# A graph network's last layer: counts adjacency kept in SBUF as bytes, its dense product spread over the third gather pass

### What is the reference?

```python
def rgcn(h, src, dst, rel, w_rel, root, bias):          # layer 2 holds two of these
    sums = segment_sum(h[src], dst * 10 + rel, N * 10)
    mean = (sums / max(cnt, 1)).reshape(N, 10, 128)
    return einsum('nrd,rdo->no', mean, w_rel) + h @ root + bias
h = relu(layernorm(x)); x = x + einsum('rni,rio->no', segment_sum(h[src] * weight, type8 * N + dst), W)
h = relu(layernorm(x)); x = x + h + alpha * (segment_sum(h[src] * weight, dst) / deg @ W.T + b)
h = relu(layernorm(x)); x = x + rgcn(relu(rgcn(h, ...)), ...)          # edge type: argmax of 10 logits
h = relu(layernorm(x)); out = segment_sum(h[src], dst) / deg @ W_rel.T + b_rel + h @ W_root.T
x = x + out / max(norm(out), 1e-12)
```

### What was edited?

In pass 2, ScalarE now writes the counts of a group into an SBUF array of bytes (25 blocks of source nodes, all 3125 destinations) in place of a buffer that is stored to DRAM; no counts are stored or loaded any more. An edge group's first column, which the group before may have begun, gets that group's share by a matmul with one more one-hot (`c_oh`) in place of a copy of the earlier column. Pass 4 is gone. As soon as a block of nodes leaves pass 3, its features are split into three bf16 parts; while the next block's groups run, ScalarE widens the block's bytes to bf16 in seven chunks, TensorE multiplies each by the three parts, and VectorE adds the result to sums for all destinations (`sums4`, in the place of `hb`). The product with the root weights is made per block too. After the last gather come the last two blocks, then the relation weights, the norms and the output for all nodes.

```diff
     tables = [nc.dram_tensor(f"node_table{i}", [N, F], F32).ap() for i in range(2)]
-    adj = [nc.dram_tensor("adjacency_weights", [P, NB, ND], F32).ap(),
-           nc.dram_tensor("adjacency_counts", [P, NB, ND], BF16).ap()]
...
+        counts8 = carve(NB * NA // 4, U8).rearrange("p (b n) -> p b n", n=NA)
+        col_counts = col[0]
+        a_oh_c = slots(carve(OHRING * GT * NB * WIN // 2, BF16), NB * WIN)
+        lo_oh_c = slots(carve(RING * GT * P // 2, BF16), P)
...
+        arow = carve(-(-N // 2), BF16)
+        parts = carve(2 * 3 * F // 2, BF16).rearrange("p (a s f) -> p a s f", a=2, f=F)
+        h4 = carve(F)
...
+        sums4 = hb[:].rearrange("p b f -> p (b f)")
...
+        def sp_pass2(sp):
+            with sp.Fori(0, NFULL) as b:
+                sp_store_block(sp, 2, b)
+            sp_store_block(sp, 2, NFULL)
...
+        def sp_leave(sp):
+            for c in range(NC):
+                b0, b1 = c * SLOTS, min((c + 1) * SLOTS, NB)
+                sp.wait_ge(x_done, c + 1)
+                if b1 * P <= N:
+                    sp.dma_start(out[b0 * P:b1 * P, :].rearrange("(b p) f -> p b f", p=P),
+                                 x[:, b0:b1, :]).then_inc(out_sem, 16)
+                else:
+                    sp.dma_start(out[b0 * P:N, :], x[0:NREST, b0, :]).then_inc(out_sem, 16)
+            sp.wait_ge(out_sem, 16 * NC)
...
-            sp_gather_pass(sp, 2)
-
-            sp.wait_ge(flushed, 16 * 2 * ITER)
-            sp_load_chunk(sp, 4, 0, True)
+            sp_pass2(sp)
             sp_weights(sp, 3)
-            sp_weights(sp, 4)
-            sp_dense_pass(sp, 4)
-            sp.wait_ge(out_sem, 16 * NB)
+            sp_last_weights(sp)
+            sp_leave(sp)
...
                 else:
-                    if k == 2:
-
-                        pool.wait_ge(flushed, 16 * ITER)
-                        pool.memset(abuf_w[:, 0:NB * CAP], 0.0).then_inc(pool_prep, 1)
                     pool.wait_ge(stored, 16 * NB * gi)
...
             ai = BUILDS[k]
             act.wait_ge(adj_done, g + (OHRING + ai * NG + 1))
             act.sem_inc(act_go, 1)
-            act.activation(abufs[ai][:, :, parity, bass.ds(place, WIN)],
-                           bank[2 + u % BANKS][:, 0:NB * WIN].rearrange("p (b n) -> p b n", n=WIN),
+            to = abuf[:, :, parity, bass.ds(place, WIN)] if k == 0 else counts8[:, :, bass.ds(place, WIN)]
+            act.activation(to, bank[2 + u % BANKS][:, 0:NB * WIN].rearrange("p (b n) -> p b n", n=WIN),
                            ACT.Copy).then_inc(placed, 1)
...
+        def act_row(act, b, c):
+
+            m, w = rows(b), min(CHUNK, N - c * CHUNK)
+            row = arow_last if isinstance(b, int) and b == NFULL else arow
+            if row is arow:
+                if not isinstance(b, int) or b:
+                    act.wait_ge(part_done, b * NC + (c + 1 - NC))
+                    act.sem_inc(act_go, 1)
+            act.activation(row[0:m, c * CHUNK:c * CHUNK + w],
+                           counts8[0:m, bass.ds(b, 1), c * CHUNK:c * CHUNK + w][:, 0, :],
+                           ACT.Copy).then_inc(arow_ready, 1)
+
+        def act_root4(act, b):
+            m = rows(b)
+            act.wait_ge(h4_T, b + 2)
+            act.activation(hT4[:, 0:m], bank[4][:, F:F + m], ACT.Copy).then_inc(hT4_ready, 1)
+
...
+                    if u >= 2 and u % 2 == 0:
+                        act_row(act, j, u // 2 - 1)
+                    stage_turn(BODY * j + HEAD, u)
+
+            for u in range(HEAD):
+                stage_turn(0, u)
+            body(0)
+            with act.Fori(1, NB - 2) as j:
+                body(j)
...
+                lo, a = ((lo_oh_w[:, s, :], a_oh_w[:, s, :]) if k == 0 else
+                         (lo_oh_c[:, u * GT + j, :], a_oh_c[:, s, :]))
+                last = pe.matmul(pa, lo, a, start=(j == 0), stop=(j == GT - 1 and carry is None))
+            if carry is not None and k == 0:
 
                 before = parity if u % RING else 1 - parity
                 pe.wait_ge(placed, g + (ai * NG + BANKS))
-                last = pe.matmul(pa.rearrange("p (b n) -> p b n", n=WIN)[:, :, 0:1],
-                                 ident_h[:, :] if ai else ident[:, :],
-                                 abufs[ai][:, :, before, bass.ds(carry, 1)], start=False, stop=True)
+                last = pe.matmul(first, ident[:, :], abuf[:, :, before, bass.ds(carry, 1)],
+                                 start=False, stop=True)
+            elif carry is not None:
+
+                s = (u * GT - 1) % (RING * GT)
+                last = pe.matmul(first, lo_oh_c[:, s, :], c_oh[:, u // HALF, u % HALF, :].unsqueeze(2),
+                                 start=False, stop=True)
             last.then_inc(adj_done, 1)
...
                     if b is not None:
                         pe_finish(pe, k, b, first_turn + u)
+                        if k == 3 and not isinstance(b, int):
+                            pe_share(pe, b - 1, first_turn + u)
                     pe_group(pe, k, g + u, u, ring_no, parity, carries[u])
 
...
+        def pe_part(pe, b, c):
+
+            m, w = rows(b), min(CHUNK, N - c * CHUNK)
+            row = arow_last if isinstance(b, int) and b == NFULL else arow
+            side = b % 2 if isinstance(b, int) and b >= NB - 2 else 0
+            pe.wait_ge(arow_ready, b * NC + (c + 1))
+            pe.wait_ge(split_ready, b + 2)
+            pe.wait_ge(part_added, b * NC + (c + (c == 0)))
+            for s in range(3):
+                last = pe.matmul(bank[2 + c % 2][:, 0:w], parts[0:m, side, s, :], row[0:m, c * CHUNK:c * CHUNK + w],
+                                 start=(s == 0), stop=(s == 2))
+            last.then_inc(part_done, 1)
+
+        def pe_turn_root4(pe, b, turned):
+
+            m = rows(b)
+            pe.wait_ge(h_done, b + (3 * NB + 2))
+            pe.wait_ge(hT_ready, turned + (ROOTS[3] * NB + 2))
+            if isinstance(b, int) and b >= NB - 2:
+                pe.wait_ge(root4_added, b + 1)
+            pe.transpose(bank[4][:, F:F + m], h4[0:m, :], ident[0:m, 0:m]).then_inc(h4_T, 1)
+
+        def pe_root4(pe, b):
+            m = rows(b)
+            pe.wait_ge(wload[4], 16 * 3)
+            pe.wait_ge(hT4_ready, b + 1)
+            pe.matmul(bank[4][0:m, 2 * F:3 * F], hT4[:, 0:m], root4, start=True, stop=True).then_inc(root4_done, 1)
+
+        def pe_share(pe, b, u):
+
+            if u == 2:
+                pe_turn_root4(pe, b, b + 1)
+            if u == 6:
+                pe_root4(pe, b)
+            if u % 2 == 1 and u // 2 < NC:
+                pe_part(pe, b, u // 2)
+
+        def pe_last(pe):
+            for b in range(NB - 2, NB):
+                pe_turn_nodes(pe, 3, b)
+                pe_turn_root4(pe, b - 1, b)
+                pe_products(pe, 3, b)
+                pe_root4(pe, b - 1)
+                for c in range(NC):
+                    pe_part(pe, b - 1, c)
+            pe_turn_root4(pe, NFULL, NFULL)
+            pe_root4(pe, NFULL)
+            pe.wait_ge(acc_done, BANKS + 3 * NG)
+            for c in range(NC + 1):
+                if c < NC:
+                    pe_part(pe, NFULL, c)
+                if c:
+
+                    pe.wait_ge(part_added, 1 + NFULL * NC + c)
+                    for b in range((c - 1) * SLOTS, min(c * SLOTS, NB)):
+                        m = rows(b)
+                        if b >= len(Y_BANKS):
+                            pe.wait_ge(y_ready, b - len(Y_BANKS) + 1)
+                        pe.matmul(bank[Y_BANKS[b % len(Y_BANKS)]][0:m, 0:F], sums4[:, b * P:b * P + m], w4,
+                                  start=True, stop=True).then_inc(y_mm, 1)
+
         def pe_dense_pass(pe, k):
-            d = DENSE[k]
             before = max(i for kk, i in GATHER.items() if kk < k)
 
...
+                    last = dve.tensor_scalar(a_oh_c[:, s, :], iota_h[:, :], akey[:, c], None, ALU.is_equal)
...
         def dve_split(dve, k, b):
...
+            last = isinstance(b, int) and b >= NB - 2
+            part = [parts[0:m, b % 2 if last else 0, s, :] for s in range(3)]
+            h = h4[0:m, :]
             dve.wait_ge(h_done, q + 2)
-            dve.sem_inc(dve_go, 1)
+            if not isinstance(b, int) or b:
+
+                dve.wait_ge(part_done, b * NC - (NC if last and b % 2 == 0 else 0))
             step_on(dve, q, dve.tensor_copy(part[0], h))
             step_on(dve, q, dve.tensor_tensor(acc[0:m, :], h, part[0], ALU.subtract))
-            dve.sem_inc(dve_go, 1)
             step_on(dve, q, dve.tensor_copy(part[1], acc[0:m, :]))
             step_on(dve, q, dve.tensor_tensor(acc[0:m, :], acc[0:m, :], part[1], ALU.subtract))
-            dve.sem_inc(dve_go, 1)
             dve.tensor_copy(part[2], acc[0:m, :]).then_inc(split_ready, 1)
-            dve.wait_ge(split_ready, b + 1)
+            dve.wait_ge(split_ready, b + 2)
+
+        def dve_part(dve, b, c):
+            w = min(CHUNK, N - c * CHUNK)
```

(219 more changed lines are left out.)

234 lines of the change are left out of this document (113 added, 121 removed).

### What did one profiled run look like?

The page is one execution under the profiler, slowest core; times in us unless marked ns, Lnnn a source line. Parts: engine busy times, 40 slices in busy tenths (PEclk is TensorE's granted clock), DMA queues, the critical chain, the costliest instruction groups (busy, mean ns, idle before and its releaser), DMA issues.

```text
span 3777.8 us, 70561 instructions
## 1 busy us (share of the span) xinstructions
PE 2548.1 (67%) x11640; PEld 1819.4 (48%) x11641; DVE 1971.6 (52%) x7062; ACT 1480.0 (39%) x4192; POOL 2295.0 (61%) x2379
## 2 busy tenths in 40 slices
PE   1888888888888975555555555554666665665678
PEld 0666666666666444444343344443444444444444
DVE  7666666666666244554444455544344444444433
ACT  2555555555555135455455554553011111111111
POOL 4676666667664027666566665653777777777720
PEclk9999999999999977776676766676556656666579
DMA  3788888888899849777678877776222222222234
GB/s 111 93 103 95 100 97 97 98 96 103 112 126 120 282 118 78 70 67 66 65 69 70 70 69 69 68 64 77 69 53 52 53 52 52 52 53 52 53 92 122
DMA packets 456799, 322.07 MB, mean 85 GB/s; under 512 B 362294, under 2 KB 398400, under 8 KB 456512
## 3 DMA queue, kind: packets, MB, share of 16 engines
q1 hardware_dynamic: 381376, 166.34, 37.8%
q0 software_dynamic: 75264, 154.29, 24.1%
HBM read 223.75 MB, written 96.72 MB: 85 GB/s over the span
## 4 chain that ended last, share of the span: by engine, by line
DMA 26%; PE 25%; issue 21%; POOL 15%; DVE 6%; ACT 2%; DVEq 2%; ACTq 2%; POOLq 0%; SPq 0%; PEldq 0%
DMA work<-node_table,stage 26%; POOL work L496 15%; PE bank L856 7%; PE bank L877 7%; PE bank L984 6%; PE bank L912 3%; DVE agg L1249 1%; DVEq L615 1%; ACTq L615 1%; ACT agg L626 1%; DVE agg L575 1%; PE bank L908 1%; PE bank L883 1%; ACT stage L647 0%; DVE work L1169 0%
## 5 line engine op out<-in xcount | busy, mean ns | idle before, releaser
L496 POOL DMA_INDIRECT work<-node_table,stage x2352 | 2282.0, 970 | 1294.1 <-issue 813.8
L856 PE MATMUL bank<-work 128*128 128x140 f32 (+1 forms) x4704 | 1213.3, 386 | 1006.5 <-DMA work<-node_table,stage 408.5
L856 PEld LDWEIGHTS bank<-work 128*128 128x128 f32 x4704 | 882.9, 253 | 1237.5 <-issue 564.9
L877 PE MATMUL bank<-agg 128*128 128x350 f32 (+1 forms) x2352 | 849.0, 475 | 0.0
L639 ACT ACTIVATE agg<-bank 128x350 f32 x784 | 371.3, 474 | 820.1 <-PE bank L883 810.0
L1196 DVE TENSOR_TENSOR agg<-agg,bank 128x140 f32 (+1 forms) x1176 | 340.9, 290 | 617.1 <-PE bank L856 488.4
L1169 DVE TENSOR_SCALAR work<-iota,key 128x140 f32<-128x140 f32 x1580 | 403.7, 297 | 391.0 <-issue 263.7
L626 ACT ACTIVATE agg<-iota,agg 128x128 f32<-128x128 f32 x1580 | 540.8, 391 | 161.4 <-issue 124.2
L877 PEld LDWEIGHTS bank<-agg 128*128 128x128 f32 (+1 forms) x2352 | 379.7, 175 | 124.8 <-issue 11.9
L631 ACT ACTIVATE agg<-agg,cols 128x256 f32<-128x256 f32 (+1 forms) x790 | 401.2, 508 | 29.6
L647 ACT ACTIVATE stage<-src 128x4 int32 (+1 forms) x588 | 115.9, 197 | 742.3 <-PE bank L856 742.3
(11 more groups left out here) (147 smaller groups left out, 1309.8 us busy)
## 6 DMA issues: line engine op xcount, KB each, us to landing
adjacency_weights<-agg SPq DMA_DIRECT2D x49, 1200.0 KB
agg<-adjacency_weights SPq DMA_DIRECT2D x30, 1280.0 KB, 6.8
work<-node_table,stage POOLq DMA_INDIRECT x2352
adjacency_counts<-agg SPq DMA_DIRECT2D x49, 600.0 KB
agg<-adjacency_counts SPq DMA_DIRECT2D x30, 640.0 KB, 4.2
agg<-in_logits SPq DMA_DIRECT2D x1, 3920.0 KB, 15.1
node_table<-work SPq DMA_DIRECT2D x48, 64.0 KB
out<-x SPq DMA_DIRECT2D x24, 64.0 KB
```

Of the source, the lines that this page charges most:

```text
L496: return pool.indirect_dma_start(dst, None, table, bass.IndirectOffsetOnAxis(ap=index, axis=0))
L856: last = pe.matmul(ps[:, 0:n], msg[:, s, :], oh[:, s % (OHRING * GT), 0:n], start=(j == 0), stop=(j == GT - 1))
L877: last = pe.matmul(pa, lo_ohs[ai][:, s, :], a_ohs[ai][:, s, :], start=(j == 0), stop=(j == GT - 1 and carry is None))
```

### How fast was the old version?

| what | value |
|---|---|
| time, median of 3 (lowest to highest) | 3626.42 us (3624.67 to 3635.26) |
| span of the profiled execution | 3777.8 us |
| busy: PE (matmul) / DVE (VectorE) / ACT (ScalarE) / POOL (GpSimd) | 2548.1 / 1971.6 / 1480.0 / 2295.0 us |
| chain that ended last: DMA / PE / issue / POOL | 26% / 25% / 21% / 15% |
| moved by DMA | 322.07 MB, mean 85 GB/s |
| stores of the counts | 49 of 600 KB |
| loads of the counts | 30 of 640 KB |
| gathers | 2352, 2282.0 us busy |

### Did it help?

Faster: a run takes 5.1% less time than it did.

The changed kernel takes 3438.85 us (median of 4, 3435.77 to 3445.07) against 3625.55 us before: ratio 0.949, 95% interval 0.946 to 0.952, 187 us less. That is the forecast direction, and 9 us above the range.

What follows compares the result with a forecast made beforehand. The second gather pass, held back by its stores, and the tail set the time: 243 + 70 - 25 = 288 us of the profiled 3778, some 276 us of the timed run, giving 3350 us, range 3260 to 3430.

Steps and rivals of the forecast that it cites:

- The stores as the limit of the second pass: Second gather pass: without the counts' stores it falls to the third's pace, 784 gathers at 0.31 us less, 243 us.
- VectorE's standstill and the late gathers as the link: Second gather pass: with the stores, TensorE stands 5.99 us for a gather's data and VectorE 6.86 us for nothing shown.
- The tail: Behind the last gather, 158 us: products move under the third pass, two estimates of 45 us are left, 70 us less.
- The price in the third pass: Per 40 us block, 8 us more on TensorE, 4 us each on ScalarE and VectorE; 20 us allowed for jitter.
- preparation: Allowance of 5 us, set against the gains along with the 20 us for jitter.
- The engines' fixed orders: Third pass: seven steps per block stand exposed, 2.4 us each, 400 us over the pass; chance of slower 0.05.

### Why was the prediction right in direction and too low in time?

**The main cause.** The kernel before stored its counts 49 times, in 192-byte pieces that start at any column, and such pieces are slow: 48 ns each in the mean, in place of 16. With the same pieces at multiples of 128 bytes, in rows of another length, and the rest of the work as it was, the old kernel takes 3498 us in place of 3623; with 24 of 25 parts of each store left out 3498 us; with the same bytes in whole rows 3492 us. The change removes the stores, and its second gather pass falls from 1134 us to 999 us, which is GpSimd's pace of 784 gathers at 1.25 us plus 19 us. The rest of the gain is the tail, 161 us to 81 us. The first gather pass takes 26 us more and gives a part back.

**The stores as the limit of the second pass: right in mechanism, wrong in size.** The prediction took the difference between the second pass and the third, 0.31 us a gather, for the whole gain: 243 us. In the profiles it is 135 us, and cutting the stores alone in the old kernel saves 131 us of timed execution. This is the step that failed. Two things went into it. The profiled execution of before spanned 3777.8 us against timed 3626 us, so it was not like the timed ones, and the prediction spread that excess evenly, by a factor of 0.96. It was not even: a second profile of the same kernel spans 3637.8 us, and of the 140 us between them 78 are in the second pass and 58 in the first, the two that store an adjacency in small pieces, and none in the third. Of the 243 us, 78 us were thus a matter of that one execution, for a reason that no run shows; what stood in the timed kernel was far less than 0.96 of it. The other 30 us are of the rates: 784 gathers at 1.556 us make 1220 us, where that pass took 1212; the changed pass ends 19 us above 784 x 1.25 = 980 us; and 3 us are rounding.

**VectorE's standstill and the late gathers as the link: borne out, with the standstill only a part.** The prediction named two waits behind a store: TensorE for a gather's data, and VectorE for nothing that the trace names. In the second profile of the old kernel VectorE stands 7.4 us in each block ahead of its copy of the ring, into which it adds the groups' windows. TensorE then lacks its one-hots, ScalarE its products, and GpSimd the indices that ScalarE copies; idle time stands in brackets:

```profile
1923.65 0.83 DVE L575 COPY agg<-agg 128x1280 f32 x1 [7.20 <-issue]
...
1926.61 1.27 PE L856 MATMUL bank<-work 128*128 128x140 f32 x4 [7.59 <-DVE work L1169]
...
1928.71 0.46 ACT L639 ACTIVATE agg<-bank 128x350 f32 x1 [7.40 <-PE bank L883]
...
1930.09 0.94 POOL L496 DMA_INDIRECT work<-node_table,stage  x1 [5.50 <-ACT stage L647]
```

GpSimd's wait for these indices over the second pass, in that profile and then in the old kernel with its stores at multiples of 128 bytes, falls by 143 us, near the 134 us by which the pass gets shorter:

```profile
POOL work L496 <- ACT stage L647: 162.8, 106, 8.4
```

```profile
POOL work L497 <- ACT stage L648: 20.1, 66, 0.3
```

With aligned stores the standstill falls from 155 us in 21 blocks to 9.6 us in 19. But it is not the only link: with uneven stores put back into the changed kernel, whose copy of the ring has no standstill, the second pass still takes 1040 us in place of 999, and TensorE waits up to 8.1 us for a gather. What VectorE waits for is not shown. That it is the fetch of the loop's instructions, held up behind the stores, fits the queue named "instruction", which moves about 5 packets in each block of this pass. The Trainium skill, "Runtime: NRT & Kernel Launch", section "Instruction fetch mechanics", says that a taken branch to a page outside the two that an engine holds makes it fetch the page by DMA before it goes on. The trace agrees only in part: 117 packets of that queue come in the old kernel's second pass, and 118 with aligned stores, where hardly a standstill is left; what differs is that one takes 0.78 us in the mean in place of 0.41.

**The tail: right in size, on terms that no row priced.** The prediction expected 90 us to be left, from two estimates of 45 us without a row behind them, and so 70 us less. The measured tail went from 161 to 81 us, 80 us less.

**The price in the third pass: 20 us allowed, nothing measured.** The pass takes 978 us with the 21 extra matmuls per block and 979 us without. Nor did preparation cost the 5 us allowed for it: the first gather starts at 42.9 us in place of 42.7. TensorE was to go from 61% busy to 82%; it went to 63%, as the granted clock rose from 0.61 to 0.73 (means between its levels of 1.2 and 2.4 GHz, 0.5 and 1) and the groups' matmuls fell from 446 to 382 ns (over 600 us of the pass in each kernel). The engines' fixed orders, the feared way to a slower kernel, exposed nothing: GpSimd still waits only 0.3 us between gathers, and the others have their slack behind its eight groups of lead.

**What was not in the sum: the first pass, about 26 us.** Its matmuls, one-hots and stores are the same, in a rebuilt program, but three profiles of the changed code show 1117 to 1126 us for it, and four profiles of the old code 1091 to 1101 us (leaving the first one out). VectorE now stands up to 4.8 us once per block there, GpSimd waits 112 us for its indices in place of 83, and the instruction queue moves 113 packets between 50 and 1100 us in place of 10. Packets and standstill go together in every profile: 10 packets and at most 2.0 us of standstill in all five of the old code, 113 packets and 4.7 or 4.8 us in all three of the changed code. By waits, the old code (second profile), then the changed one, from 100 to 1100 us:

```profile
DVE work L1167 <- issue: 106.4, 71, 1.9
```

```profile
DVE work L1319 <- issue: 171.0, 83, 4.8
```

No run isolated which edit brings this about. With 135 + 80 - 26, and 5 us of a shorter gap ahead of the third pass, the sum is 194 us of profile, near the 187 us measured. The 25 us allowed for the third pass and for preparation weren't needed there; that a loss of the same size came up here is luck, and so the error in the second pass stands nearly alone in the miss of 89 us.

**What stays open.** With slow pieces put back into the changed kernel the loss is 43 us, not 131. The old second pass was more sensitive to them than the new one; its loop code, its copied carry column and its store's source all differ, and they were not tried one by one. The first pass still stores its weights at any column; whether aligned places would shorten it was not tried.

### What carries over to other kernels?

When a profiled execution is 4% longer than the timed ones, don't scale a stage's gain by the ratio of the totals: take a second profile, or put the excess into the stages with the suspected contention, and widen the range by it. Look at what a store's pieces cost by the queue's row (share x 16 engines x time / packets) before counting packets or bytes: here changed places in DRAM did for the second pass all that removing the store did, 125 us of the 187. Work moved under a stage that one engine paces was free here, as the other engines kept their slack; TensorE's share rose by 2 points, where a sum at the lower clock said 21.

### What did the runs show of the hardware?

192-byte pieces stored at multiples of 128 bytes took 16 to 21 ns each in the mean, and those at any even byte 48 to 56 ns, because of a quarter to a third of them that took over 40 ns; in one profiled execution the latter, and with them both passes that store an adjacency, took longer still than in another. The Trainium skill, "DMA: Bandwidth & Descriptors", section "Specifications", asks for at least 512 bytes per transfer for line rate and says that below this the DMA engine reads, modifies and writes. Here pieces of 192 bytes, well below that, cost the kernel nothing at aligned places and 125 us at uneven ones: for this kernel the place (start and row length, changed together) decided, not the size.
